# Causal attention with heads of 64: the products with the values moved between the two groups of transposes of a period

**Profile.** One profiled execution on the slowest core, in us unless ns is written; L12 is line 12 of the kernel. 1 busy time (PEld: TensorE's weight loads), 2 busy tenths in 40 slices (PEclk: granted clock), 3 DMA queues, 4 the chain that ended last, 5 costly groups with the idle time before them and its releaser, 6 DMA issues. The chain is left out here.

```text
span 4374.4 us, 69426 instructions
## 1 busy us (share of the span) xinstructions
PE 3550.7 (81%) x21662; PEld 2230.9 (51%) x21662; DVE 2757.5 (63%) x5656; ACT 2262.5 (52%) x5203; POOL 1777.8 (41%) x1799
## 2 busy tenths in 40 slices
PE   4799787999688996979996766668699699597986
PEld 2455474555565554745555533346477333374332
DVE  3577575777576775757765744457466487364784
ACT  1555454555455554545554534356344366485574
POOL 0688424888127884248871211015233011121011
PEclk8899898999899998989998987889899799797898
DMA  0211021111121111111111100011100000111000
GB/s 28 58 34 36 23 86 58 35 35 33 54 77 38 37 35 40 66 60 36 36 28 67 71 14 8 5 54 69 44 1 1 28 7 7 52 61 46 4 7 15
DMA packets 74343, 163.77 MB, mean 37 GB/s; under 512 B 27424, under 2 KB 28704, under 8 KB 65568
## 3 DMA queue, kind: packets, MB, share of 16 engines
q1 hardware_dynamic: 74016, 159.79, 11.6%
HBM read 97.99 MB, written 1.97 MB: 23 GB/s over the span
## 5 line engine op out<-in xcount | busy, mean ns | idle before, releaser
L481 POOL TENSOR_TENSOR by_head<-by_head,small 128x128 f32<-128x128 f32 (+3 forms) x1024 | 780.0, 793 | 213.0 <-DVE small L510 213.0
L438 ACT ACTIVATE by_head<-psum,small 128x128 f32<-128x128 f32 (+3 forms) x1024 | 536.3, 534 | 637.2 <-DVE small L506 637.2
L1029 PE MATMUL psum<-h_parts,w_parts 128*128 128x512 f32 x2304 | 600.2, 399 | 94.0 <-DVE w_parts L1125 94.0
L1195 POOL TENSOR_TENSOR x<-x,tmp 128x512 f32<-128x512 f32 x200 | 274.8, 1376 | 935.8 <-DVE tmp L1178 647.8
L506 DVE TENSOR_REDUCE small<-psum 128x1 f32<-128x128 f32 (+3 forms) x1024 | 430.5, 482 | 207.9 <-PE psum L363 206.8
L1029 PEld LDWEIGHTS psum<-h_parts,w_parts 128*128 128x128 f32 x2304 | 444.0, 193 | 193.0 <-DVE w_parts L1125 97.4
L373 PE MATMUL psum<-const,by_head 128*128 128x128 f32 x2560 | 382.7, 276 | 97.8 <-ACT gates L445 66.9
L1029 PE MATMUL psum<-parts,w_parts 128*128 128x512 f32 x1440 | 404.4, 398 | 70.8 <-DVE parts L1130 66.9
L373 PEld LDWEIGHTS psum<-const,by_head 128*128 128x128 f32 x2560 | 278.4, 141 | 285.0 <-issue 241.6
L1130 DVE TENSOR_TENSOR parts<-tmp,parts 128x512 fp32r<-128x512 f32 x448 | 353.6, 797 | 77.7 <-ACT parts L1081 76.6
L800 DVE TENSOR_REDUCE tmp<-psum 128x1 f32<-128x512 f32 x512 | 326.5, 681 | 97.7 <-PE psum L663 97.6
(11 more groups left out here) (249 smaller groups left out, 6258.3 us busy)
## 6 DMA issues: line engine op xcount, KB each, us to landing
gates<-gates_by_expert SPq DMA_DIRECT2D x54, 1024.0 KB, 5.4
tmp<-tmp SPq DMA_DIRECT2D x768, 64.0 KB, 2.0
w<-l0f_experts_dram SPq DMA_DIRECT2D x36, 384.0 KB, 3.0
w<-l0f_attn_dram SPq DMA_DIRECT2D x4, 1408.0 KB, 6.5
h<-x SPq DMA_DIRECT2D x20, 256.0 KB, 2.3
w<-l2f_experts_dram SPq DMA_DIRECT2D x9, 514.5 KB, 3.5
w<-l1f_experts_dram SPq DMA_DIRECT2D x9, 448.0 KB, 3.3
s<-x SPq DMA_DIRECT2D x3, 1024.0 KB, 5.1
```

The costliest lines, as they stand in the source:

```text
L438: nc.scalar.activation(probs(u), s_bank(u), ACT.Exp, bias=neg_max(u), accum_out=row_sum(u))\
L481: nc.gpsimd.tensor_tensor(probs(u), probs(u), row_inv(u).to_broadcast([P, width(u // 2)]), ALU.mult)\
L1029: ins = nc.tensor.matmul(bank, w_part(a, slot, name, f), values(b), start=first and i == 0, stop=last and i == 2)
L1195: nc.gpsimd.tensor_tensor(acc, acc, part(c), ALU.add).then_inc(s["acc_done"], 1)
```

**Timings so far.**

- median of 3 runs: 4379.76 us (4378.14 to 4384.66)
- the profiled execution's own time: 4376.06 us
- its span in the profile: 4374.4 us
- TensorE matmul busy: 3550.7 us (81%)
- VectorE busy: 2757.5 us (63%)
- ScalarE busy: 2262.5 us (52%)
- GpSimd busy: 1777.8 us (41%)
- products with the values of the four layers (L388), within: 138.9 to 2288.0 us
- granted TensorE clock, 140 to 400 us (first attention layer): 1.00

**Reference program.**

```python
L, H, NH, NKV, HD = (4, 128, 16, 4, 64)
def _attention(x, wq, wk, wv, wo, cos, sin, causal_bias):
    q = (x @ wq).reshape(b, s, NH, HD).transpose(0, 2, 1, 3)
    k = (x @ wk).reshape(b, s, NKV, HD).transpose(0, 2, 1, 3)
    v = (x @ wv).reshape(b, s, NKV, HD).transpose(0, 2, 1, 3)
    q = q * c + _rot_half(q) * sn
    k = k * c + _rot_half(k) * sn
    k = jnp.repeat(k, rep, axis=1)
    v = jnp.repeat(v, rep, axis=1)
    scores = jnp.einsum('bhqd,bhkd->bhqk', q, k) / jnp.sqrt(HD)
    scores = scores + causal_bias
    attn = jax.nn.softmax(scores, axis=-1)
    out = jnp.einsum('bhqk,bhkd->bhqd', attn, v)
    out = out.transpose(0, 2, 1, 3).reshape(b, s, NH * HD)
    return out @ wo
```

**Modification.** The products with the values, which closed TensorE's order of a period, are issued between the first group of transposes (with the work of place 0 before it) and the work of place 1, which the second group follows. The output product y goes from place 1 of a step's period 2 to place 0, ahead of the first transposes. No instruction is added or taken away, and the orders of the other engines are as they were.

```diff
-    WORK = ((0, 1, "k", 1), (1, 0, "v0", 1), (1, 1, "q0", 1), (2, 1, "y", -1), (3, 0, "v1", 1), (3, 1, "q1", 1))
+    WORK = ((0, 1, "k", 1), (1, 0, "v0", 1), (1, 1, "q0", 1), (2, 0, "y", -1), (3, 0, "v1", 1), (3, 1, "q1", 1))
@@
                 for what, n in work_at(d, 0):
                     use_work(what, n)
                 if 0 <= d - 1 < PERIODS:
                     transposes(2 * d - 2)
+                if 0 <= d - 2 < PERIODS:
+                    values(2 * d - 4)
+                    values(2 * d - 3)
                 for what, n in work_at(d, 1):
                     use_work(what, n)
                 if 0 <= d - 1 < PERIODS:
                     transposes(2 * d - 1)
-                if 0 <= d - 2 < PERIODS:
-                    values(2 * d - 4)
-                    values(2 * d - 3)
```

**Effect.** The edit saved 1.3% of the run time.

The kernel after takes 4319.41 us (median; 4317.93 to 4327.77) against 4382.21 us for the kernel before, measured alongside: a ratio of 0.9866 (95% interval 0.9845 to 0.9888), 62.8 us faster. The profiled execution of after took 4318.42 us, with a span of 4316.7 us. (In the table of the time before, 138.9 to 2288.0 us is where the scores lie; the products with the values start within 153.0 to 2296.6 us.)

A forecast was written before the change was run, and what follows sets the result against it. The prediction took the attention periods to be bound by TensorE and VectorE handing over to each other. A net 0.35 us a step (22 us) plus 14 us for making values gave 36 us, so 4344 us, range 4300 to 4375.

The forecast's parts named there:

- The main cause: In the attention periods, value products fill TensorE's 0.57 us wait for the first transposes' copies and leave the masks-to-masks loop.
- y's move: In period 2, y still can't start before the output copy and the transposes come behind it: about 0.35 us lost.
- Period 0: VectorE's maxima beginning period 1 waited 0.92 us for the masks; period 0 was to give back 0.7 us of it.
- periods 1 and 3 stay bound by VectorE: Maxima beginning periods 0 and 2 start with no wait, so periods 1 and 3 were to give nothing back.
- The term for the steps that make values: When a batch's values are made, the projection no longer waits for their copy: 3.5 us a layer, 14 us in all.
- The feared rival: Period 0 gains nothing, GpSimd handing over too late, while period 2 loses 0.35 us: 4402 us; slower had chance 0.10.

**Why the direction was right and the size too small.**

**The main cause.** The forecast was that the products with the values, moved into TensorE's wait for the copies of the first transposes, leave the path from one period to the next. That held. Before, TensorE's second group of transposes waited for the copies of the first, which ScalarE and VectorE make only behind maxima and exponentials of the new scores, and the products with the values and the next scores stood behind that wait. Put ahead of the second transposes, the value products run inside the wait and leave the loop from one group of masks to the next. The idle time ahead of the transposes fell from 97.8 to 10.1 us. With the value products moved and y, the product with the output weights, left in place, the kernel took 4293.6 us against 4383.4: this one move makes the whole gain, 100 us in the four attention layers, more than the change as a whole (63 us).

**y's move is a loss, as forecast, and larger than forecast.** The forecast was 0.35 us more for period 2, because the first transposes then come behind y, and y can't start before the copy of the output. (The rows before give 0.44 for it: the transposes start at 264.03 us and y, behind them, at 264.47.) Period 2 grew by 0.58 us (5.56 to 6.14). With the value products moved alone it took 5.70 us, so y's place makes 0.44 us of period 2, as those rows have it, and 0.57 us of an ordinary step (20.93 to 21.50). In a layer's first step, which has no y, period 2 fell from 6.30 to 4.26 us. With y alone moved, the kernel took 4426.3 us, 43 us more than before, and period 2 grew by 0.96 us. What the forecast left out is that TensorE stands at y for the copy: 25.2 us in all in the kernel after, 12.4 with y alone moved, 3.5 before. That it reaches y earlier once its other waits are gone is a reading of these three numbers; no run tried it by itself.

**Period 0: right.** The forecast was 0.7 us, since VectorE waited 0.92 us there for the masks; measured 0.83 us (5.52 to 4.69), and that wait fell to 0.09 us.

**The step that failed: "periods 1 and 3 stay bound by VectorE".** They were forecast to give nothing and gave 0.41 us (5.68 to 5.27) and 0.17 us (5.57 to 5.40). That the maxima start with no recorded wait shows that VectorE was as late as TensorE, not that it alone was late, and not that its own chain keeps its length. Two things came of that. First, both chains were of about the same length: with its cosine products made to read PSUM, where each takes a constant 0.69 us, the kernel before kept its step (22.32 us against 22.33), for the masks then came last. With the same products in both kernels, so that VectorE's part is held constant, the change takes 0.46 us off each of periods 1 and 3 (5.57 to 5.11 us): TensorE's wait held these periods too. Second, in the new order VectorE's chain itself became shorter, because its cosine products met GpSimd's work differently. They are products of two operands in SBUF, and their groups show it (before, then after; all layers):

```profile
L501 DVE TENSOR_TENSOR tmp<-tmp,positions 128x512 f32<-128x512 f32 x192 | 202.1, 1053 | 88.8 <-ACT tmp L432 88.8
```
```profile
L501 DVE TENSOR_TENSOR tmp<-tmp,positions 128x512 f32<-128x512 f32 x192 | 178.9, 932 | 105.1 <-ACT tmp L432 105.1
```
The mean fell from 1053 to 932 ns, in the ordinary steps from 1.27 to 0.80 us in period 1 and from 1.07 to 0.97 us in period 3. That is 23 us of VectorE's time that the forecast held constant, and only with TensorE's wait gone could it shorten an ordinary step: read from PSUM, at 0.69 us each, the cosine products took 6 us off the four layers of the kernel before, all of it in their first steps, and 23 us off those of the kernel after. The timelines show the meeting, for the cosine product of period 1, before and then after:

```profile
261.66 2.06 POOL L481 TENSOR_TENSOR by_head<-by_head,small 128x384 f32<-128x384 f32 x2
...
261.77 1.27 DVE L501 TENSOR_TENSOR tmp<-tmp,positions 128x512 f32<-128x512 f32 x1 [0.31 <-ACT tmp L432]
```
```profile
257.00 0.74 DVE L501 TENSOR_TENSOR tmp<-tmp,positions 128x512 f32<-128x512 f32 x1 [0.39 <-ACT tmp L432]
...
257.15 1.06 POOL L481 TENSOR_TENSOR by_head<-by_head,small 128x256 f32<-128x256 f32 x1
```
Before, the product began 0.11 us behind a 384-wide one of GpSimd and took 1.27 us; after, it began 0.15 us ahead of a 256-wide one, took 0.74 us itself (GpSimd's instruction in front of that had 0.20 us to go), and GpSimd's took 1.06 us, where the mean of that shape had been 0.61 us in the kernel before. All 192 products of each kernel follow this: one lasts 0.69 us plus what GpSimd's instruction that runs at its start has still to go, less 0.14 us and never less than nothing, to within 0.005 us. In either kernel 184 of them start beside such an instruction, and the other 8 take 0.69 us. The Trainium skill, page "SBUF — State Buffer", section "SBUF: two separate sides", says that VectorE's instructions with two SBUF inputs and those of GpSimd that read SBUF share a port pair as a lock, which the one that starts first holds to its end. The trace agrees: the one that came second is the long one in both cases. The 180 products that were made to read one operand from PSUM took 692 ns in the mean in either kernel; in the kernel before all of them started beside an instruction of GpSimd, with up to 0.80 us of it to go, and took 691 to 693 ns.

**The term for the steps that make values: wrong.** 14 us were counted for the projections that no longer wait for the copy of the values, 3.5 us of "about 5" in a layer. (The row of 3.7 us in 240 us makes 5.9 in a layer of 381 us; the whole trace has 17.8 us, 4.5 a layer.) That wait is gone, but these steps fell by 0.68 us, less than the ordinary ones (0.83 us): in the change as a whole nothing came of it. Two things held them, y's place and VectorE. With the value products moved and y left in place, these steps fell by 1.65 us and the ordinary ones by 1.40 us, 0.25 us more for each of the 12, which is 3 us in all where 14 were counted. With the cosine products from PSUM in the new order they fell by 0.87 us more than in the kernel after, so VectorE's side of the loop held them too.

**The sum.** 36 us were forecast, 63 us measured, all of it in the four layers (63.0 us; the rest of the program 5 us longer in the profiled executions). For an ordinary step the forecast was 0.35 us: 0.7 less in period 0, 0.35 more in period 2. It was 0.83 us: 0.83, 0.41 and 0.17 less in periods 0, 1 and 3, 0.58 more in period 2. The mis-sized part of a step is periods 1 and 3. Of the 63 us the 44 ordinary steps make 36.5 and the 12 with values 8.2; the other 18 us lie in the first step of each layer (8.6) and behind the start of its last (9.5), which the forecast counted like the others, at 0.35 us each. So the time came within the forecast's range in part by luck, with errors on both sides: the term of 14 us brought nothing, and periods 1 and 3 and the ends of the layers, put at next to nothing, brought more. The feared rival, GpSimd handing over too late, did not happen: the wait of the transposes that the profile puts down to it (an inferred releaser) fell from 15.1 to 2.6 us.

**What stays open.** Reading the cosine products from PSUM made the kernel before 21.6 us faster by the medians, and its layers in the profiled execution show 6 us of it. With the value products moved alone, the layers gained 100 us and the medians 90. Why the time outside the layers, where the code is the same, differs by such amounts between executions was not tried.

**What to carry to other kernels.**

When an engine with a fixed order waits for the answer to its own last work, put independent work that is ready into that wait, and then look at what the moved work and its neighbours now wait for: here the value products paid 100 us in the layers, and the output product, moved ahead along with them, gave back 37. A start without a wait on the engine that ends last means only that it arrived no earlier than its input; two chains of nearly equal length both have to be shortened, and the room behind each has to be read from its own durations. Durations that depend on which instruction of another engine they meet are not constants of a forecast.

**What the runs showed of the hardware.**

A VectorE product of two SBUF operands of 128x512 took between 0.69 and 1.66 us in this kernel: 0.69 us plus what was left, at its start, of the instruction that GpSimd was running, less 0.14 us, for each of the 192 products of the kernel before and of the kernel after to within 0.005 us. With one operand in PSUM it took 692 ns in the mean, whatever GpSimd was running. The addition of y to the output, also one operand from PSUM and one from SBUF, took 667 to 690 ns in every one of its 64 executions before. TensorE was at a granted clock of 0.98 in the layers before and after, so the 63 us are no effect of the clock.
